# The condition table's transfers move from SyncE's queue to GpSimd's in the opening of an fp32 feed-forward kernel

## The edit

The two transfers of the table leave SyncE's queue. GpSimd waits until the front features of pair 0 have landed, issues both transfers, and then does its six low pieces in the same order as before and the two copies of the table. SyncE issues the condition numbers and the four groups of pair 2 directly behind the back half of pair 1.

```diff
             for g in GROUPS:
                 load_half(1, g, BACK, s_xq[1])
-            for b in range(BP):
-                sp.dma_start(table[rows(b), :, :], cond_w).then_inc(s_table, DMA)
+
             sp.dma_start(cond_sb[:, :], cond.rearrange("(a b) -> a b", a=1)).then_inc(s_cond, DMA)
             load_quarters(2, 2)
             load_quarters(3, 3)
...
-            for n in range(len(PIECES)):
-                first_low(0, n)
-                first_low(1, n)
-            pool.wait_ge(s_table, BP * DMA)
-            for at in (0, 2 * D):
+            def table_high(at):
+                pool.wait_ge(s_table, BP * DMA)
                 nc.gpsimd.tensor_copy(parts[:, :, at:at + D], table[:, :, :]).then_inc(s_thi, 1)
+
+
+            pool.wait_ge(s_front[0], DMA * NQ)
+            for b in range(BP):
+                nc.gpsimd.dma_start(table[rows(b), :, :], cond_w).then_inc(s_table, DMA)
+            first_low(0, 0)
+            first_low(1, 0)
+            first_low(0, 1)
+            first_low(1, 1)
+            first_low(0, 2)
+            first_low(1, 2)
+            table_high(0)
+            table_high(2 * D)
             take_low(2, THIRD)
```

## What the kernel has to compute

```python
W = weights[condition]                         # (128, 64, 64), condition: 128 numbers below 16
g = jnp.einsum('bct,bcd->bdt', x, W)           # x: (128, 64, 1024) fp32
w = w_q.astype(jnp.float16) * scale[None, :]   # w_q: (1024, 1024) int8
out = x + jnp.einsum('bsi,io->bso', g, w) + bias
```

## The kernel as it stood

| | |
|---|---|
| time, median of 3 runs | 536.23 us (536.22 to 536.42) |
| the profiled execution | 536.57 us, span 534.9 us |
| TensorE busy | 528.5 us (99%), 2350 matmuls, granted clock full throughout |
| VectorE, ScalarE, GpSimd busy | 447.8, 454.5, 419.1 us |
| table's load | 2 issues by SyncE from 10.81 us, 256 KB each |
| SyncE's 64 KB issues of pairs 0 and 1 (x12), issue to landing | 2.0 / 2.4 / 3.4 us (least, median, most) |

### Its profile

How to read it: one execution, slowest core, us unless ns; L and a number is a source line. 1 busy time by engine, 2 the same in 40 slices (tenths; PEclk the granted TensorE clock), 3 DMA queues, 4 the chain that set the end, 5 groups by cost and what they waited for, 6 DMA issues and landing times.

```text
span 534.9 us, 9059 instructions
## 1 busy us (share of the span) xinstructions
PE 528.5 (99%) x2350; PEld 350.1 (65%) x2350; DVE 447.8 (84%) x552; ACT 454.5 (85%) x707; POOL 419.1 (78%) x266
## 2 busy tenths in 40 slices
PE   8999999999999999999999999999999999999997
PEld 4788776666666666666666666666666666666664
DVE  7888788988888888888888888888898888988874
ACT  6788889888988988988988988999989999898661
POOL 2546878887787887787887878899988999878783
PEclk9999999999999999999999999999999999999999
DMA  6988687778877778777779777788789797886656
GB/s 184 240 191 217 166 206 204 182 184 218 195 184 209 170 192 227 172 195 191 180 203 217 175 201 182 187 216 181 190 195 219 201 201 179 225 200 146 191 119 237
DMA packets 58764, 103.94 MB, mean 194 GB/s; under 512 B 6609, under 2 KB 41682, under 8 KB 58738
## 3 DMA queue, kind: packets, MB, share of 16 engines
q1 hardware_dynamic: 49058, 71.13, 42.5%
q0 software_dynamic: 8640, 31.46, 35.6%
q10 hardware_dynamic: 1040, 1.05, 0.6%
HBM read 69.01 MB, written 34.60 MB: 194 GB/s over the span
## 4 chain that ended last, share of the span: by engine, by line
PE 97%; DMA 1%; DVE 1%; ACT 0%; SPq 0%; issue 0%; DVEq 0%; POOL 0%; POOLq 0%
PE g_ps L824 39%; PE g_ps L831 36%; PE o_ps L902 11%; PE g_ps L811 11%; DMA wq_words<-in_L_ffn_w_q_dram 1%; PE g_ps L922 0%; PE g_ps L853 0%; DVE gg L682 0%; DVE w L698 0%; ACT w L520 0%; POOL xt_lo L421 0%; DVEq L142 0%; ACT gg L515 0%; SPq L284 0%; SPq L291 0%
## 5 line engine op out<-in xcount | busy, mean ns | idle before, releaser
L824 PE MATMUL g_ps<-w,xt_hi 128*128 128x512 f32 x896 | 237.0, 407 | 0.0
L682 DVE TENSOR_TENSOR gg<-g_ps,gg 64x512 fp32r<-64x512 f32 x248 | 170.9, 689 | 41.7 <-ACT gg L515 35.4
L831 PE MATMUL g_ps<-w,lo 128*128 128x512 f16 x896 | 203.8, 380 | 0.0
L824 PEld LDWEIGHTS g_ps<-w,xt_hi 128*128 128x128 f32 x896 | 168.6, 188 | 42.6
L515 ACT ACTIVATE gg<-g_ps 64x512 fp32r<-64x512 f32 x248 | 146.2, 590 | 51.6 <-PE g_ps L824 42.5
L380 POOL TENSOR_TENSOR res<-res,bias_bc 128x1024 f32<-128x1024 f32 x60 | 129.6, 2161 | 58.9 <-DVE res L710 58.6
L710 DVE TENSOR_TENSOR res<-o_ps,low 64x1024 f32<-64x1024 f32 x120 | 146.7, 1222 | 8.2 <-ACT low L532 4.6
L831 PEld LDWEIGHTS g_ps<-w,lo 128*128 128x128 f16 x896 | 81.2, 98 | 104.9 <-issue 15.5
L371 POOL TENSOR_TENSOR lo<-xt,xt_hi 128x1024 f16<-128x1024 f32 x56 | 140.9, 2516 | 3.7 <-ACT xt_hi L482 3.5
L532 ACT ACTIVATE low<-o_ps 64x1024 f32<-64x1024 f32 x124 | 125.4, 1011 | 7.0 <-PE o_ps L902 5.4
L676 DVE STREAM_TRANSPOSE xt<-xq 128x1024 f32<-128x1024 f32 x62 | 77.2, 1245 | 23.2 <-POOL xq L387 20.9
(11 more groups left out here) (55 smaller groups left out, 180.1 us busy)
## 6 DMA issues: line engine op xcount, KB each, us to landing
out_dram<-res SPq DMA_DIRECT2D x61, 512.0 KB, 3.1
xq<-in_x_dram SPq DMA_DIRECT2D x240, 128.0 KB, 4.1
res<-in_x_dram POOLq DMA_DIRECT2D x60, 512.0 KB, 5.6
wq_words<-in_x_dram SPq DMA_DIRECT2D x2, 512.0 KB, 6.5
xq<-out_dram SPq DMA_DIRECT2D x8, 128.0 KB, 3.8
res<-in_x_dram SPq DMA_DIRECT2D x2, 512.0 KB, 4.6
xq<-in_x_dram SPq DMA_DIRECT2D x12, 64.0 KB, 2.4
out_dram<-wq_words SPq DMA_DIRECT2D x3, 256.0 KB, 3.8
```

The costliest lines, as they stand in the source:

```text
L682: nc.vector.tensor_tensor(gg[two][b][rows(1 - b), cols(h)], g_ps[two][h][rows(b), :], gg[two][b][rows(b), cols(h)].bitcast(fp32), ALU.subtract
L824: last = nc.tensor.matmul(g_ps[two][h][:, :], xt_hi[two][:, k, :], w[:, k, cols(h)], start=(first and k == 0), stop=(not first and k == KT ...
L831: last = nc.tensor.matmul(g_ps[two][h][:, :], lo16[two][:, k, :], w16[:, k, cols(h)], start=(first and k == 0), stop=(not first and k == K ...
```

## A guess before measuring

TensorE was taken to bound the kernel, busy for 528.5 of 534.9 us. A gain of 0 and a cost of 0.15 us on 536.23 us gave about 536.4 us, range 535.9 to 537.2 us.

## Measured

About level: a run takes 0.37% more time than it did.

The changed kernel takes 538.08 us (median of 7 runs, 537.65 to 540.27) against 536.26 us (median of 7, 536.16 to 536.48): ratio 1.0037, interval 1.0028 to 1.0046. It is slower by 1.82 us. The forecast was 536.4 us, within 0.2% of the kernel before.

The account below looks back on a forecast made before the run.

Parts of the forecast that it names:

- GpSimd's issues before its first subtraction: GpSimd, opening: two table issues at 0.6 to 1.0 us each delay its subtraction; cost 0 to 0.4 us, likeliest 0.15 us.
- No gain from the earlier features of pair 2: Pair 2's transpose could start up to 1.2 us sooner, but TensorE is then busy with pairs 0 and 1; gain 0.
- the shared DMA engines: Opening: the table's 512 KB share them with last weight blocks and pair 1's back half; products come later, no cost added.
- the strongest way to slower: Opening: GpSimd's issues doubled, or weights and back half over 2 us late; TensorE starts over 1.1 us later, 537.7 us; 0.15.

## Afterwards

### Why the prediction was wrong

**The main cause.** The table's 512 KB, issued by GpSimd from 5.7 us instead of by SyncE from 10.8 us, are under way when SyncE issues the third weight block (7.0 to 8.9 us; one load, which brings the blocks 4 to 7 of w) and the back half of pair 1 behind it. The block lands at 13.71 instead of 11.0 us, and VectorE starts on it at 13.73 instead of 11.56 us. TensorE loses 0.70 us waiting for it and 0.90 us waiting for the last piece of pair 1, whose own load is as late and which stands behind the block on VectorE: 1.60 us of the 1.82 us. It is shown by dose (11.56 us and 536.26 us in the kernel before): with half of the table issued early the block was scaled from 12.38 us and the kernel took 536.69 us; with all of it 13.73 us and 538.08 us; with 512 KB more 15.85 us and 541.62 us. Held back until the block had landed, by the same engine and queue, the table left the block alone (11.02 us), and the kernel took 536.95 us.

**GpSimd's issues before its first subtraction: size too high.** The prediction put the whole cost, 0.15 us, on GpSimd issuing both transfers before its first subtraction. Both issues took 1.26 us together where 1.2 to 2.0 us had been allowed. GpSimd was free at 6.97 us, and the first subtraction began at 7.61 us, after 0.64 us of idle time. They cost 0. (Features issued up to 3.1 us that take up to 3.4 us land by 6.5 us, not by the 6.2 us of the prediction; they had landed by 5.71 us, so the slip changed nothing.)

**No gain from the earlier features of pair 2: right, for one more reason.** They were issued 0.9 us earlier (11.69 against 12.58 us; the prediction said 1.2 us), but VectorE, itself held up by the block, took them 0.9 us later than before (18.87 against 17.93 us). With pair 2 early and the table behind it the kernel took 536.76 us, so their early issue does not cause the 1.3 us that went away there.

**The step that failed: the shared DMA engines were named and not priced.** The prediction said that the table would share them with the weights and the back half of pair 1, and set the term to zero because the products come "a microsecond or more behind the converted operands". That slack was read well: in the kernel before, ScalarE had widened the block 2.0 us before its product (13.84 and 15.83 us), and the low part of pair 1 was ready 1.0 us before its own (15.80 and 16.76 us). What was missing is the delay to set beside it. 0.52 MB at the 205 to 243 GB/s that the engines moved from 6 to 12 us before is 2.2 to 2.6 us; measured were 2.7 us (11.0 to 13.71 us).

The slack of the block in full has two parts. It landed at 11.0 us before and VectorE took it up at 11.56 us: 0.5 us. From VectorE's start on the block to pair 1's product the changed kernel needed 18.09 - 13.73 = 4.36 us, and that product was due at 16.76 us in the kernel before, so the block had to be taken up by 12.40 us: another 0.84 us. Together that is 1.4 us, and 2.7 - 1.4 = 1.3 us is what pair 1's product was late (18.09 against 16.76 us; the stalls are 1.60 us because the trace of the changed kernel was 0.3 us ahead of that of before until the first of them). The same 4.36 us holds elsewhere: 15.85 + 4.36 = 20.21 us with the extra 512 KB, and 12.38 + 4.36 = 16.74 us with half of the table, where the product started at 20.21 and 16.76 us.

**The other side was named, with another path.** The sentence on the strongest way to slower had the weights and the back half over 2 us late, for 537.7 us, and gave it and a doubled cost of the issues 0.15 together. That lateness is what happened. But it had TensorE start its run over 1.1 us later, and TensorE started on time (8.40 us against 8.65 us before) and stalled in the middle of it, at 16 and 18 us. A delay of 2.2 to 2.6 us against a slack of 1.4 us was the likely case, not the tail.

On the Trainium skill: the page "DMA: Bandwidth & Descriptors", section "Issuing engines are not separate DMA queues", says that DMAs started from the scalar, sync or gpsimd engine run on the same 16 DMA engines and interleave. The traces agree: SyncE's queue moved 0.80 MB instead of 1.20 MB from 6 to 12 us while GpSimd's moved 0.52 MB. In SyncE's queue the table had stood behind all that was needed sooner; issued by GpSimd at 5.7 us it had its share at once.

**What stays open.** Three variants have neither of the two stalls, or next to nothing of them, and still stay 0.45 to 0.7 us above the kernel before: the table issued by SyncE behind pair 2 (536.76 us), the table held back on GpSimd until the block had landed (536.95 us), and half of it early (536.69 us). In the second, 0.5 us of longer waiting at pair 2 account for most of it. In the first, the traced execution was a fast one, and its 0.2 us are a longer wait at pair 2; in the third, TensorE lost 0.2 us at pair 1's product. What the rest is, and why the runs of the first and the third scatter over 0.8 to 1.0 us where those of the kernel before scatter over 0.2 us, was not found. It was not separated, either, what the earlier features of pair 2 add once the block is late: in the changed kernel they are issued at 11.69 us, while the block is still under way. Issued 0.3 us later, they left the time at 538.00 us; a kernel with the whole table early and pair 2 as late as before was not run.

### What to carry to other kernels

When a transfer moves to another engine's queue, write down which loads are in flight at its new moment and which of them has the earliest deadline; then set the moved bytes over the rate of that stretch (here 0.52 MB at 205 to 243 GB/s, 2.2 to 2.6 us) beside the slack of that load (1.4 us). Take the slack from the landing, along the whole order of the engine that receives the load, to the product that needs it, and do it for each load in flight: here the stall for the late block (0.70 us) was followed by a longer one (0.90 us) for the features issued behind it. In this kernel the table delayed neither of these loads when it stood behind them in SyncE's queue; issued by GpSimd it cost 1.8 us beside them, and about 0.5 us when it ran beside the features of pair 2 instead. The moment of the bytes made the difference, not the queue as such.

### What the runs showed of the hardware

- TensorE's clock: with 512 KB more issued early, after waits of 2.64 us and 0.73 us with four matmuls between, the granted clock fell to 0.50, its 1.2 GHz level, from about 20.1 to 23.5 us. The changed kernel's waits, 0.5 and 0.7 us, left it at 1.00 in the traced execution. The drop cost 1.52 us, more than a quarter of the 5.4 us that kernel lost. One of the changed kernel's seven runs took 540.27 us with a mean granted clock of 0.996, where the others had 0.999 or 1.000 and the kernel with 512 KB more had 0.993 to 0.996; it was not traced, so a like drop there is likely and not shown.
- GpSimd's issue of a plain 256 KB load took 0.54 to 0.75 us, and one of a plain 512 KB load 0.58 us, where its loads of 512 KB that add to what is in the tile took 0.84 us or more in the kernel before: the size of the transfer did not set it.
- SyncE's issues were held up in the changed kernel: one of 64 KB, at 9.4 us, took 0.87 us instead of 0.43 us, in a stretch (8 to 12 us) in which the DMA engines moved 253 GB/s instead of 205 GB/s.
- With pair 2 early and the table behind it in SyncE's queue, GpSimd's subtraction of two SBUF operands took 3.38 us instead of 2.40 us while VectorE's subtraction of two SBUF operands took 1.96 us instead of 1.18 us:

```profile
18.98 1.96 DVE L738 TENSOR_TENSOR parts<-table,parts 128x1024 fp32r<-128x1024 f32 x1 [1.35 <-POOL parts L428]
```

```profile
19.82 3.38 POOL L366 TENSOR_TENSOR end_g<-xt,end_g 128x1024 fp32r<-128x1024 f32 x1
```

The Trainium skill's "GPSIMD Engine Reference", section "Key points", says that GpSimd shares its SBUF interfaces with VectorE and contends with it when VectorE has two SBUF inputs; this trace agrees. VectorE's subtraction began beside a copy of the table by GpSimd, which ended 0.9 us later, at 19.87 us, and lost 0.8 us; GpSimd's subtraction then began 1.1 us before VectorE's ended, and lost 1.0 us. In the kernel before, VectorE's subtraction ran beside no work of GpSimd, and GpSimd's beside no instruction of VectorE with two SBUF operands. Each lost about the time for which it ran beside the instruction that had begun first.
